# Leaving the last 11 of 49 destination blocks out of a graph kernel's adjacency build and summing them in layer 1 by row gathers

## The edit

The adjacency is built, stored and multiplied for blocks 0 to 37 only. The last 11 blocks of layer 1 are summed as layers 2 and 3 do it, from gathers of rows of `x`: 94 chunks, two to a visit, so 47 visits, spread over the groups from block 4 to the start of block 23 (VISIT_AT). `mid`, which holds the sums, starts in its last 11 blocks from transposed rows of `x`. Gathered rows go to a ring of 4 in a part of `mid` that the dense blocks fill later. The degrees of the pairs that are no longer built are counted from a gather of their destinations alone. The products with W0 of the last 11 blocks come at the end. The diff, cut:

```diff
...
     NBATCH = -(-NPAIR // BATCH)
-    DENSE = HI - HI * 11 // 49
+    DENSE = (HI - HI * 11 // 49) // 2 * 2
...
     NCH = -(-E * (N - SPARSE_FROM) // (N * CHUNK)) + 4
     FIRST_CH = CH - NCH
+    BUILT = DENSE // 2
+    COUNTED = NSUPER - BUILT
+    FIRST_RING = 4 if DENSE >= 32 else 2
+    RING_FROM = DENSE - 1 - FIRST_RING * J
+    TAIL_FROM = RING_FROM - 2 * COUNTED
...
@@ -659,6 +664,16 @@
...
+        first_rows = cut(RING_FROM * P, FIRST_RING, J, P, of=mid)
+        first_in, tail_in = [sem(f"first_in{k}") for k in range(FIRST_RING)], sem("tail_in")
+        first_mark = cut(NCH * J, 4, J, WIN, of=scratch)
...
+        TURN_AT = 14
+        VISITS = -(-NCH // 2)
+        VISIT_FROM, VISIT_END = 4 * PER_BLOCK, (RING_FROM + 2) * PER_BLOCK
+        VISIT_AT = [VISIT_FROM + v * (VISIT_END - VISIT_FROM) // VISITS for v in range(VISITS)]
...
@@ -784,6 +801,102 @@
...
+                def chunks_of(v):
+
+                    return range(2 * v, min(2 * v + 2, NCH))
+
+                def mark_visit(dve, v):
+
+                    for c in chunks_of(v):
+                        after(dve, summed, c - 3)
+                        here = first_mark[:, c % 4]
+                        nc.vector.tensor_tensor(here, bcast(iota_win, 1, J), bcast(dst_rel[:, FIRST_CH + c, :], 2, WIN),
+                                                ALU.is_equal).then_inc(hot, 1)
+                    for c in chunks_of(v):
+                        here = first_mark[:, c % 4]
+                        dve.wait_ge(hot, c + 1)
+                        nc.vector.tensor_tensor(here, here, bcast(sparse_weight[:, c, :], 2, WIN), ALU.mult
+                                                ).then_inc(marked, 1)
+
+                def add_visit(dve, v):
+
+                    for c in chunks_of(v):
+                        base = load_base(FIRST_CH + c, SUM_FROM)
+                        dve.wait_ge(summed, chunks_of(v)[-1] + 1)
+                        after(dve, added, c)
+                        here = mid[:, bass.ds(base, WIN)]
+                        bank_of = product_bank[(VISIT_AT[v] // PER_BLOCK + 1) % 2]
+                        nc.vector.tensor_tensor(here, here, bank_of[:, c % 2 * WIN:(c % 2 + 1) * WIN], ALU.add
+                                                ).then_inc(added, 1)
+
+                def sum_visit(pe, v):
+
+                    b = VISIT_AT[v] // PER_BLOCK
+                    after(pe, saved, b - 2)
+                    after(pe, added, 2 * v)
+                    for c in chunks_of(v):
+                        k = c % FIRST_RING
+                        pe.wait_ge(first_in[k], LAND * (c // FIRST_RING + 1))
+                        pe.wait_ge(marked, c + 1)
+                        for j in range(J):
+                            ins = nc.tensor.matmul(product_bank[(b + 1) % 2][:, c % 2 * WIN:(c % 2 + 1) * WIN],
+                                                   first_rows[:, k, j, :], first_mark[:, c % 4, j, :],
+                                                   start=(j == 0), stop=(j == J - 1))
+                        ins.then_inc(summed, 1)
+
...
+                def gather_visit(pool, v):
+
+                    for c in chunks_of(v):
+                        after(pool, summed, c - FIRST_RING + 1)
+                        gather_chunk(pool, idx_all[:, FIRST_CH + c, :], first_rows[:, c % FIRST_RING],
+                                     first_in[c % FIRST_RING], table, P)
...
+                def last_product(pe, b):
+
+                    after(pe, saved, b - 1)
+                    n = count_of(b)
+                    nc.tensor.matmul(product_bank[b % 2][:, 0:n], w0[:, layer, :], mid[:, nodes_of(b)],
+                                     start=True, stop=True).then_inc(product, 1)
...
@@ -839,11 +952,11 @@
                         wide = sp.value_load(wide_int[0:1, 0:1], min_val=0, max_val=1)
                         with sp.If(wide < 1):
                             if first:
-                                for b in range(HI):
-                                    sp.wait_ge(group_saved, min(PER_BLOCK * (b + 1), NGROUP))
+                                for b in range(DENSE):
+                                    sp.wait_ge(group_saved, PER_BLOCK * (b + 1))
                                     sp.dma_start(adjacency[b], place[b % PLACES].rearrange("p h d -> p (h d)")
...
@@ -876,9 +989,22 @@
                                     pool.wait_ge(runs_counted, s - 1)
                                     gather_run(pool, s)
                                 pool.wait_ge(starts_set, 2)
-                                for s in range(2, NSUPER):
+                                for s in range(2, BUILT):
                                     pool.wait_ge(stage_turned, s - 1)
                                     gather_pairs(pool, s)
+                                    if s == 2:
+                                        for i in range(COUNTED):
+                                            pool.indirect_dma_start(
+                                                out=tail_dst[:, i, :], out_offset=None, in_=dst_words,
+                                                in_offset=bass.IndirectOffsetOnAxis(
+                                                    ap=pair_start[:, BUILT + i:BUILT + i + 1], axis=0)
+                                            ).then_inc(tail_in, 16)
+                                    for v in range(VISITS):
+                                        if PAIRS_FREE(s) <= VISIT_FREE(v) < PAIRS_FREE(s + 1):
+                                            gather_visit(pool, v)
+                                for v in range(VISITS):
+                                    if VISIT_FREE(v) >= PAIRS_FREE(BUILT):
+                                        gather_visit(pool, v)
                             else:
                                 pool.wait_ge(h_stored, 16 * H_STORES * layer)
                                 for c in range(NCH):
...
@@ -899,13 +1025,31 @@
                         wide = dve.value_load(wide_int[0:1, 0:1], min_val=0, max_val=1)
                         with dve.If(wide < 1):
                             if first:
-                                for q in range(NBATCH):
+                                nc.vector.memset(mid[:, SUM_FROM:SPARSE_FROM], 0.0)
+                                nc.vector.memset(mid[:, N:], 0.0)
+                                for q in range(DENSE * PER_BLOCK // PER_BATCH):
                                     s, c = divmod(q, P // BATCH)
+                                    if q == VISIT_FROM // PER_BATCH - 2:
+                                        dve.wait_ge(weight_in, 16 * WEIGHT_LOADS)
+                                        dve.wait_ge(sum_set, 1)
+                                        mark_visit(dve, 0)
+                                        mark_visit(dve, 1)
+                                    for v in range(VISITS):
+                                        if VISIT_AT[v] // PER_BATCH + 2 == q:
+                                            add_visit(dve, v)
+                                            if v + 2 < VISITS:
+                                                mark_visit(dve, v + 2)
                                     build_batch(dve, q)
-                                    if 2 <= c < 5 and s + 1 < NSUPER:
-                                        index_pairs(dve, s + 1, 2 * (c - 2))
-                                        index_pairs(dve, s + 1, 2 * (c - 2) + 1)
-                                    if 6 <= c < 8 and s + 1 < NSUPER:
+                                    if q == 10:
+                                        dve.wait_ge(tail_in, 16 * COUNTED)
+                                        for i in range(COUNTED):
+                                            nc.vector.tensor_scalar(tail_rel[:, i, :], tail_dst[:, i, :],
+                                                                    pair_node[:, BUILT + i:BUILT + i + 1], None,
+                                                                    ALU.subtract).then_inc(tail_index, 1)
+                                    if 1 <= c < 4 and s + 1 < BUILT:
+                                        index_pairs(dve, s + 1, 2 * (c - 1))
+                                        index_pairs(dve, s + 1, 2 * (c - 1) + 1)
+                                    if 6 <= c < 8 and s + 1 < BUILT:
                                         split_weights(dve, s + 1, 2 * (c - 6))
                                         split_weights(dve, s + 1, 2 * (c - 6) + 1)
                                     if q == P // BATCH - 1:
...
-                                for b in range(((NBATCH - 1) * PER_BATCH - 8) // PER_BLOCK - 1, HI):
+                                for b in range(DENSE - 2, HI):
                                     stats_of(dve, b)
...
@@ -987,10 +1132,13 @@
                             pe.wait_ge(x_in, 32)
                         with pe.If(wide < 1):
                             if first:
```

(100 more changed lines are left out.)

## The computation

```python
for i in range(3):
    agg = jax.ops.segment_sum(h[src] * w[:, None], dst, num_segments=N)
    x = h + agg
    x = jax.nn.relu(_bn(x @ W0s[i], bn1_g[i], bn1_b[i]))
    x = x @ W1s[i]
    x = jax.nn.relu(_bn(x, bn2_g[i], bn2_b[i]))
    h = _bn(x, bn3_g[i], bn3_b[i])
    if i != 2:
        h = jax.nn.relu(h)
```

## Where the time went without the edit

| what | value |
|---|---|
| median of 3 runs | 4569.68 us (4567.72 to 4573.22) |
| the profiled execution: time, span | 4568.94 us, 4567.2 us |
| PE busy | 3941.5 us (86%) |
| DVE busy | 2882.6 us (63%) |
| ACT busy | 1964.0 us (43%) |
| POOL busy | 2419.3 us (53%) |
| mean granted clock of TensorE | 0.94 |

### Profiler output for the unedited kernel

How to read it: one execution, slowest core, us unless ns; L and a number is a source line. 1 busy time by engine, 2 the same in 40 slices (tenths; PEclk the granted TensorE clock), 3 DMA queues, 4 the chain that set the end, 5 groups by cost and what they waited for, 6 DMA issues and landing times. The chain is left out here.

```text
span 4567.2 us, 102890 instructions
## 1 busy us (share of the span) xinstructions
PE 3941.5 (86%) x36229; PEld 3628.3 (79%) x36229; DVE 2882.6 (63%) x10455; ACT 1964.0 (43%) x5235; POOL 2419.3 (53%) x2496
## 2 busy tenths in 40 slices
PE   2999999999699997999965888888888888888887
PEld 2899999999699996999953777777777776777776
DVE  5788888888511114111144777777777777777777
ACT  3444444444300003000031666666666666666665
POOL 3201101010177771777702777777777777777775
PEclk6999999999899998999976999999999999999998
DMA  4334343433577773777713333333333333333332
GB/s 145 146 149 169 151 148 150 166 153 144 193 285 290 299 285 144 279 298 288 297 63 83 83 87 84 85 87 84 86 85 85 85 83 84 87 85 87 83 86 61
DMA packets 234969, 665.91 MB, mean 146 GB/s; under 512 B 74098, under 2 KB 173627, under 8 KB 218456
## 3 DMA queue, kind: packets, MB, share of 16 engines
q1 hardware_dynamic: 150328, 488.87, 28.6%
q0 software_dynamic: 80048, 169.85, 14.8%
q10 hardware_dynamic: 4080, 0.54, 0.1%
HBM read 485.58 MB, written 173.48 MB: 144 GB/s over the span
## 5 line engine op out<-in xcount | busy, mean ns | idle before, releaser
L635 POOL DMA_INDIRECT arena<-att_rows,idx_all x1612 | 1556.8, 966 | 567.2 <-issue 490.9
L693 PE MATMUL bank<-arena 128*128 128x128 f32 (+1 forms) x12250 | 1574.2, 281 | 12.0 <-issue 12.0
L693 PEld LDWEIGHTS bank<-arena 128*128 128x128 f32 x12250 | 1448.6, 193 | 12.5 <-issue 12.5
L635 POOL DMA_INDIRECT work<-h_rows,idx_all x752 | 711.3, 946 | 529.9 <-DMA h_rows<-arena 285.5
L1086 ACT COPY arena<-bank 128x392 f32<-128x392 f32 x782 | 380.8, 487 | 609.9 <-PE bank L1002 608.0
L2010 PE MATMUL bank<-work,arena 128*128 128x128 f32 x3224 | 521.0, 311 | 97.0 <-ACT work L1904 92.8
L1002 PE MATMUL bank<-work 128*128 128x100 bf16 x9375 | 531.3, 209 | 67.6 <-DVE work L830 43.6
L2010 PEld LDWEIGHTS bank<-work,arena 128*128 128x128 f32 x3224 | 439.8, 212 | 188.1 <-ACT work L1904 187.3
L1002 PEld LDWEIGHTS bank<-work 128*128 128x128 bf16 x9375 | 484.9, 98 | 91.2 <-DVE work L830 56.6
L830 DVE TENSOR_TENSOR work<-work,scratch 128x1600 bf16<-128x1600 bf16 x588 | 546.8, 986 | 0.0
L775 DVE TENSOR_TENSOR scratch<-scratch,bank 128x32 f32 x188 | 35.5, 189 | 755.8 <-PE bank L784 755.8
(11 more groups left out here) (224 smaller groups left out, 6428.1 us busy)
## 6 DMA issues: line engine op xcount, KB each, us to landing
arena<-adjacency SPq DMA_DIRECT2D x76, 3136.0 KB
adjacency<-arena SPq DMA_DIRECT2D x49, 3136.0 KB
scratch<-in_edge_attr SPq DMA_DIRECT2D x402, 128.0 KB
arena<-att_rows,idx_all POOLq DMA_INDIRECT x1612
work<-h_rows,idx_all POOLq DMA_INDIRECT x752
h_rows<-arena SPq DMA_DIRECT2D x24, 256.0 KB
att_rows<-work SPq DMA_DIRECT2D x25, 128.9 KB
work<-in_x SPq DMA_DIRECT2D x25, 125.0 KB
```

The costliest lines, as they stand in the source:

```text
L635: pool.indirect_dma_start(out=out_rows[:, j, 0:width], out_offset=None, in_=table, in_offset=bass.IndirectOffsetOnAxis(ap=chunk_idx[:, j:j ...
L693: ins = nc.tensor.matmul(agg_bank[b % 2][:, 0:n], h_nodes[:, i, :], source[:, i, 0:n], start=(i == 0), stop=(i == last))
```

## On the chip

Run time went down by 0.76%.

The changed kernel takes 4535.45 us (median of 6 runs, 4531.65 to 4538.81), the kernel before 4570.27 us beside it (6 runs). The ratio is 0.9924, with a 95% interval of 0.9913 to 0.9936: 35 us less, where 116 were forecast. The profiled execution's span is 4533.7 us, TensorE's mean granted clock in it 0.928. Layer 1 ends 37 us sooner: the first wide product of the next stage starts at 1150.60 us, and at 1187.73 us before. The stages behind it keep their length within 4 us.

What follows compares the result with a forecast made beforehand. TensorE was taken to set layer 1's pace, other stages keeping their work. In us: -236 (blocks) + 76 (sums) + 6 (last products) + 3 (transposes) + 35 (waits) = -116, so about 4454 us, range 4420 to 4510.

Steps and rivals of the forecast that it cites:

- What is removed: Layer 1, TensorE's path: leaving out 11 of 49 blocks at 21.6 us each removes about 236 us.
- The sums' matmuls: Layer 1, TensorE: 94 chunks of four f32 matmuls come back at 0.81 us each, 76 us.
- The last products and the transposes: Layer 1: 11 last products behind the loop, about 6 us, and transposes ahead of it, about 3 us.
- GpSimd issues 376 gathers of 0.946 us, 356 us, in the 490 us of the visits; it fits.: Layer 1's visits: GpSimd's row gathers, priced as in layers 2 and 3, need 356 us and fit in 490.
- The waits of TensorE and VectorE for each other: Layer 1: waits from coupling by two buffers and from adds before the third group, 35 us allowed.
- The other side: Layer 1: all row gathers at 2.166 us, GpSimd needs 815, TensorE waits some 325, kernel near 4745 us; chance slower 0.09.

## Review

### Why the prediction was wrong

The direction was right and the size was not: 4454 us forecast with a range of 4420 to 4510, 4535 measured.

The main cause is that in layer 1 GpSimd could not issue the row gathers as fast as TensorE could use them. It needed 1.51 us for each of 376 gathers, and with 33 pair gathers in between (they fetch what the adjacency build needs) it issued without a break for 624 us. TensorE waited 75.2 us for rows, and ran part of the time at its lower clock. With one gather in four left out, and all work of TensorE and VectorE kept, the kernel took 4438.4 us, 97 us less; with half of them left out it took 4435.1 us.

**What is removed.** I took 11 blocks at 21.6 us, 236 us. The trace of the kernel before has 21.48 us from block to block, so this held.

**The sums' matmuls.** I took 0.81 us of TensorE for each of 94 chunks, 76 us. Two chunks take 1.70 us from start to start in the changed kernel (466.49 to 468.19), so 80 us. This held.

**The last products and the transposes.** I took 6 and 3 us. The products run from 1140.51 to 1145.4 us, 5 us. The transposes of x rows fit into a wait: layer 1's first group starts at 73.11 us, at 72.74 before.

**"GpSimd issues 376 gathers of 0.946 us, 356 us, in the 490 us of the visits; it fits."** This is the step that failed: GpSimd's 356 us were 624, by three terms. The first was visible before: the price of an issuing engine is the distance from start to start, and GpSimd showed 0.30 us between gathers that nothing released. I multiplied busy time alone, and so left out 376 x 0.30 = 113 us. The second was visible too: GpSimd kept its pair gathers, 33 of them in that stretch, 56 us with their gaps. The third is the neighbour: I took the 0.946 us from layers 2 and 3, where VectorE is little used, while in layer 1 it runs its batch operations most of the time. There a gather took 1.208 us, 99 us more in all. With a quarter of the gathers left out, where TensorE set the pace, the stretch from the first row gather to the last was 530 us long. By an estimate from these figures, GpSimd would have filled 525 us of it at 0.946 us a gather with gaps and pair gathers counted, which fits barely; at 1.208 us it was 95 us over.

That the neighbour lengthens the gathers was tested: with VectorE's batch operations cut to a third the mean gather fell to 1.014 us, and the kernel took 4434.4 us, 101 us less. Of these, 82 were won in the visits' stretch, where TensorE's wait for rows fell from 75.2 to 14.6 us. The same cut in the kernel before, which has no row gathers in layer 1, won 44.5 us in all, at 0.76 us a block. Over the 18.6 blocks of the visits that is about 14 us, and with a quarter of the gathers left out TensorE was idle 21 us there; so, by estimate, some 60 to 70 of the 82 us are the gathers'. VectorE's busy share alone is no sign of it: in the attention VectorE was busy 77% of the time and a gather took 0.966 us in the mean. In layer 1 its operations are the batches', bf16, most of them 0.9 to 1.2 us long. Which property of them counts no run here shows.

The Trainium skill describes such a neighbour in "SBUF — State Buffer", in the section "SBUF: two separate sides": a DMA issued from GpSimd has its descriptors written by GpSimd's cores, and while VectorE runs an operation of its 2-port modes GpSimd is locked out of the port pair that they share. The same page, in its section "Who interferes with whom", gives tensor_tensor no 2-port mode and has it contend, with both inputs in SBUF, only with what GpSimd reads there; a probe is told of in which it did not stall a DMA. The batch operations here are tensor_tensor with both inputs in SBUF, and on the last point this trace differs, and the measurement decides: gathers with nothing beside them took 0.943 us, those beside over 0.5 us of VectorE 1.342 us, and of the 160 row gathers over 1.05 us 114 ended 0.07 to 0.095 us ahead of the end of a product. That looks like a gather held until the product is through. That the port pair is the reason no run here shows.

**The waits of TensorE and VectorE for each other.** I allowed 35 us. With three of four gathers, where GpSimd no longer held TensorE up, TensorE waited 12.1 us for VectorE, 11.6 of them for adds at the third group of a block, and was idle for 11.8 us more that ended with nothing that the profile names; the stretch was 499 us long, 21 us over the 398 of its blocks and the 80 of the sums. So 35 us was too much, by some 14 us. In the changed kernel itself TensorE waited 3.6 us for VectorE, and 8.8 us ended with nothing named, beside the 75 us for rows.

**The clock.** I had no term for it. The visits' stretch is 597 us long in the changed kernel with 509 us of TensorE busy at a clock of 0.91, and 499 us with 478 busy at 0.99 when a quarter of the gathers is left out, with the same number of matmuls. So of the 98 us, 67 are idle time and 31 the same work at a lower clock. The Trainium skill, "TensorE: Matmul & The Clock Gate", section "What's actually happening", says that the gate lets through fewer pulses when the engine has been less busy of late; the trace agrees: after a wait of 8.16 us a chunk's matmuls took 1.92 us, where they had taken 1.05 us before it.

**The other side.** The way to a slower kernel that I named was this very mechanism at 2.166 us a gather, the length of one pair gather beside the busy VectorE. The sign that I read was a true one: with the lighter VectorE that pair gather took 1.030 us. I gave it as all or nothing, though, where the truth lay a fifth of the way from 0.946 to 2.166, and gave the likely case the undisturbed price. Where between the two the mean would lie, no row of the kernel before told.

The account closes: 236 us removed; the visits' stretch, some 18.6 blocks or 398 us, took 596, which is 198 us more (80 for the sums, about 97 that went with a quarter of the gathers, 21 for the rest); 5 us for the last products. That leaves 33 us, and 35 were measured.

### What to carry to other kernels

Price an engine that issues transfers by the distance from one start to the next in the trace, gaps without a releaser and the engine's older work included, and compare the sum with the stretch it has; busy time alone made a full engine look four fifths used. Take that price beside the very operations that it will have as neighbours: a gather that cost 0.94 us beside a quiet VectorE cost 1.21 to 1.29 us beside the batch operations of layer 1, and 0.97 us in the attention, where VectorE was busy 77% of the time with others. When an engine that was off the path gets new work of nearly the length of the stretch, expect the paced engine to lose twice, by its wait and by the clock behind it.

### What the hardware showed that I had not expected

- The gathers' mean length depends on what VectorE does beside them: 1.014 us with the light batches, 1.208 us with the full ones, 1.290 us with a quarter of the gathers left out, where VectorE was busy 82% of the visits' stretch and not 69%. In the attention it is 0.966 us with VectorE busy 77%, so its busy share alone does not set it.
- Waits of TensorE for rows, 75.2 us over 18 waits, came with a further 31 us in which the same matmuls ran slower.
- VectorE's cut made the kernel before 44.5 us faster though TensorE had been busy 389 of 400 us: a small rest of idle time on the busiest engine, repeated in each of 49 blocks, was 0.76 us a block. In the changed kernel the same cut won only 2 us in the 15 blocks behind the visits; why, no run here shows.
